# First attention: the first group's six stack loads issued by ScalarE in a queue of their own, in place of SyncE

### What does this kernel compute?

```python
q, k, v = heads(einsum('bsi,oi->bso', x, w_qkv) + b_qkv)   # 16 heads of 16
q, k = rope(q), rope(k)
scores = einsum('bhqd,bhkd->bhqk', q, k) * scale            # masked causally
ex = exp(scores - max(scores))
attn = ex / (sum(ex) + 1e-08)
out = einsum('bsi,oi->bso', heads_joined(einsum('bhqk,bhkd->bhqd', attn, v)), w_out) + b_out
x = layernorm(x + out)
```

### What was edited?

In the causal (first) attention ScalarE, after the exponentials of head 5, waits for the stores of q and k and for the scores of head 3, and issues the six loads of the first group in its own queue. SyncE no longer issues them; its first loads are now those of the second group, and the waits for the stores stand there. The transfers themselves, the semaphore that they raise and who waits for it are the same. The second attention keeps its order.

```diff
--- before.py
+++ after.py
@@ -480,6 +480,20 @@
                                 act.activation(probs[:, g % 2, j, c * S:c * S + width[c]], e_ps[:, e_bank(s, c), 0:width[c]],
                                                ACT.Exp, scale=SCALE).then_inc(e_exped, 1)
 
+                        if causal and s == 5 and exists(b + 1):
+
+                            act.wait_ge(q_written, (b + 2) * DMA)
+                            act.wait_ge(k_written, (b + 2) * DMA)
+                            if b == -1:
+                                act.wait_ge(const_made, CONSTS)
+                                act.wait_ge(ks_filled, 1)
+                            at(act, e_scored, (b * H + GH) * NE)
+                            for n, (rq, rk) in enumerate(((0, 0), (0, 1), (1, 0))):
+                                for dram, stack, r in ((q_dram, qs, rq), (k_dram, ks, rk)):
+                                    act.dma_start(stack[n * HD:(n + 1) * HD, 0:GH, :].bitcast(F32),
+                                                  dram[bass.ds(b + 1, 1), r, :, 0:GH, :].rearrange("o d h t -> (o d) h t")
+                                                  ).then_inc(stack_landed[0], DMA)
+
                         if s == 0 and exists(b + 1):
                             src = rot if causal else qf
 
@@ -796,10 +810,10 @@
                                 for n, r in enumerate((0, 1, 0)):
                                     sp.dma_start(ks[n * HD:(n + 1) * HD, 1 - par, :].bitcast(F32),
                                                  k_parts[:, r, :].bitcast(F32)).then_inc(ks_landed, DMA)
-                        if s in (5, 7, 11, 15) and exists(b + 1):
+                        if s in (5, 7, 11, 15)[1 if causal else 0:] and exists(b + 1):
 
                             gt = (5, 7, 11, 15).index(s)
-                            if gt == 0:
+                            if gt == (1 if causal else 0):
                                 sp.wait_ge(q_written, (b + 2) * DMA)
                                 if causal:
                                     sp.wait_ge(k_written, (b + 2) * DMA)
```

### What did one profiled run look like?

How to read it: one execution, slowest core, us unless ns; L and a number is a source line. 1 busy time by engine, 2 the same in 40 slices (tenths; PEclk the granted TensorE clock), 3 DMA queues, 4 the chain that set the end, 5 groups by cost and what they waited for, 6 DMA issues and landing times. The chain is left out here.

```text
span 3553.7 us, 60273 instructions
## 1 busy us (share of the span) xinstructions
PE 2931.3 (82%) x19160; PEld 2156.7 (61%) x19160; DVE 2217.0 (62%) x5293; ACT 1827.6 (51%) x3453; POOL 1562.8 (44%) x1720
## 2 busy tenths in 40 slices
PE   5999999999977664899999039999999999996575
PEld 4677777777655554899999014454554554446565
DVE  4666676767745446344444648778778777874476
ACT  2555555555543331566666326656656665662154
POOL 5464545555427777688887410111111011013456
PEclk9999999999988887899999559999999999995588
DMA  4656565656525556688888942322322322214432
GB/s 95 118 103 132 102 130 94 128 103 129 100 79 175 199 202 222 135 144 143 146 144 136 296 143 61 66 54 69 75 55 61 75 63 60 64 40 137 150 104 85
DMA packets 296877, 410.21 MB, mean 115 GB/s; under 512 B 37246, under 2 KB 243583, under 8 KB 287360
## 3 DMA queue, kind: packets, MB, share of 16 engines
q1 hardware_dynamic: 238592, 317.44, 37.6%
q0 software_dynamic: 57984, 88.91, 12.2%
HBM read 214.31 MB, written 189.27 MB: 114 GB/s over the span
## 5 line engine op out<-in xcount | busy, mean ns | idle before, releaser
L480 ACT ACTIVATE l_probs<-l_ps_exp 128x512 f32<-128x512 f32 (+1 forms) x1792 | 952.3, 568 | 721.3 <-PE l_ps_exp L342 718.4
L319 PE MATMUL l_ps_max<-l_k_stack,l_q_stack 126*128 126x512 f32 (+3 forms) x2048 | 769.8, 395 | 78.5 <-DVE l_row_max L658 25.7
L658 DVE TENSOR_REDUCE l_row_max<-l_ps_max 128x1 f32<-128x512 f32 x1024 | 681.4, 686 | 226.2 <-PE l_ps_max L319 209.4
L342 PE MATMUL l_ps_exp<-l_q_stack,l_k_stack 128*128 128x512 f32 (+3 forms) x2048 | 695.1, 381 | 11.0 <-ACT l_probs L480 10.3
L319 PEld LDWEIGHTS l_ps_max<-l_k_stack,l_q_stack 126*128 126x128 f32 x2048 | 393.5, 192 | 290.2 <-DVE l_row_max L658 193.4
L366 PE MATMUL l_ps_o<-l_probs,l_v_ones 128*32 128x512 f32 (+3 forms) x4096 | 466.3, 528 | 21.3 <-POOL l_probs L707 11.7
L342 PEld LDWEIGHTS l_ps_exp<-l_q_stack,l_k_stack 128*128 128x128 f32 x2048 | 371.2, 192 | 109.9 <-ACT l_probs L480 43.6
L734 POOL TENSOR_TENSOR l_x_residual<-l_x_residual,l_b_out 128x1024 f32<-128x1024 f32 x32 | 76.3, 2385 | 706.0 <-DMA l_x_residual<-x 706.0
L707 POOL TENSOR_SCALAR_AFFINE_SELECT l_probs<-l_probs 128x384 f32<-128x384 f32 (+1 forms) x512 | 197.6, 411 | 331.5 <-ACT l_probs L480 331.5
L1801 POOL DMA_INDIRECT e_sorted_rows<-e_x_rows,e_positions x256 | 278.0, 1086 | 99.7 <-issue 76.8
L2050 POOL DMA_INDIRECT e_sum<-e_y_tile,e_x_tile x181 | 281.1, 1553 | 65.7 <-issue 50.5
(11 more groups left out here) (315 smaller groups left out, 6833.3 us busy)
## 6 DMA issues: line engine op xcount, KB each, us to landing
l_q_stack<-l_q_stacked SPq DMA_DIRECT2D x384, 128.0 KB, 4.9
e_x_tile<-e_sorted_rows SPq DMA_DIRECT2D x272, 138.0 KB
l_q_stacked<-l_q_parts SPq DMA_DIRECT2D x32, 1024.0 KB, 5.8
l_k_stack<-l_k_stacked SPq DMA_DIRECT2D x192, 128.0 KB, 7.1
l_x_to_turn<-x SPq DMA_DIRECT2D x32, 512.0 KB, 5.3
l_k_stacked<-l_k_parts SPq DMA_DIRECT2D x16, 1024.0 KB, 4.9
l_x_residual<-x SPq DMA_DIRECT2D x32, 512.0 KB, 6.6
x<-l_y_out SPq DMA_DIRECT2D x32, 512.0 KB, 5.2
```

What stands on the lines that cost most here:

```text
L319: mm = pe.matmul(m_ps[:, m_bank(part), col:col + w], qs[0:MAX_ROW, hm, qb * P:(qb + 1) * P], kr, start=True, stop=not causal)
L342: mm = pe.matmul(e_ps[:, e_bank(s, bk), col:col + w], kr, qs[:, s, q0:S], start=True, stop=True)
L480: act.activation(probs[:, g % 2, j, c * S:c * S + width[c]], e_ps[:, e_bank(s, c), 0:width[c]], ACT.Exp, scale=SCALE).then_inc(e_exped, 1)
L658: dve.tensor_reduce(col, m_ps[:, m_bank(part), :], AX.X, ALU.max).then_inc(m_reduced, 1)
```

### What were the times without the change?

| | before |
|---|---|
| time, median of 3 runs (lowest to highest) | 3555.66 us (3554.28 to 3556.66) |
| the profiled execution: its own time, its span | 3555.5 us, 3553.7 us |
| busy share of the span: TensorE, VectorE, ScalarE, GpSimd | 82%, 62%, 51%, 44% |
| from 600 to 670 us: TensorE, VectorE, ScalarE, GpSimd busy | 66.27, 47.56, 40.07, 34.66 us of 70 |
| granted TensorE clock, 600 to 670 us | 1.00 |
| first group's six loads issued, in the sample near 640 us | 643.61 to 646.44 us |

### What was expected?

TensorE was taken to bound the first attention, with ScalarE mostly waiting for it. Some 15 us of waits for loads removed, less 6 us of ScalarE's time, gave 9 us gained: 3546.5 us, between 3538 and 3558.

### Faster or slower?

New time over old: 1.0037, so close to no change.

| | before | changed |
|---|---|---|
| time, median of 6 runs (lowest to highest) | 3554.97 us (3552.53 to 3557.32) | 3568.23 us (3564.12 to 3572.65) |
| ratio to before, 95% interval | | 1.0037 [1.0024, 1.0050] |
| the profiled execution: its own time, its span | 3555.5 us, 3553.7 us | 3564.12 us, 3562.4 us |
| last output of the first attention issued, in those profiles | 1041.67 us | 1047.18 us |

The kernel became slower by 13 us. The profiled execution of the changed kernel is the quickest of its six runs and shows 8.7 us of the 13. Of those, 5.5 us lie in the first attention; the other 3.2 us lie behind it, where the two programs are the same.

A forecast was written before the change was run, and what follows sets the result against it.

The forecast's parts named there:

- the wait for the stacks would go wholly: First attention, next sample's first head: TensorE's wait for the first group's loads, about 1.0 us per sample, some 15 us, vanishes.
- the store of k would hold the loads next: Store issued at 635.40 us lands about 640.2, a median 4.8 us later; loads can then start 3.3 us earlier.
- ScalarE's waiting and issuing would cost 0.4 us per sample, 6 us in all: After head 5, ScalarE's next exponential starts 1.3 us late; TensorE loses 0.1 us directly, 0.4 with knock-on delays and late stores.
- the change takes the row maxima out of the way: SyncE's wait for row maxima, which kept the first group's loads until 643.61 us, no longer delays those loads.
- 15 - 6 = 9 us gained: First attention: some 15 us of TensorE's waits for loads removed, less 6 us for ScalarE's time.
- the 15 samples of the steady part: Samples that overlap with one before, in the first attention; each was counted as waiting about 1.0 us for the loads.
- The strongest way to end slower: ScalarE held 2 us longer, TensorE stops about 2 us in 15 samples: 30 us against 15, about 3571 us; slower 0.16.

### Why was the prediction wrong?

The prediction was 3546.5 us, 9 us faster; measured were 3568.23 against 3554.97 us, 13 us slower.

**The main cause.** The loads were moved ahead of the row maxima of the third group, two transfers of 8 KB that the exponentials need at head 8. Before, SyncE sent these first and then 768 KB of loads; they landed in 1.8 to 2.7 us and TensorE never waited for them. With the loads in ScalarE's queue they are issued while the 768 KB are under way and land in 5.1 to 6.3 us, and TensorE waits 15.6 us for them in 13 samples. Of these, 8.0 us stand in place of another wait at the same head, and 7.6 us are new. With ScalarE's time and the start, both below, that used up the 13.1 us of waits for the stacks that the change took away. The cause was shown from both sides. With ScalarE issuing only the first head (192 KB), and SyncE the other three heads behind the row maxima, the waits for stacks and for row maxima were both gone between 200 and 1000 us and the kernel took 3547.75 against 3556.58 us, a ratio of 0.9970 [0.9957, 0.9983]. That kernel also leaves the start to SyncE, but with the start alone given back the changed kernel still took 3564.81 us, so the start is the smaller part. With SyncE itself issuing all six loads ahead of the row maxima, and nothing asked of ScalarE, TensorE waited 28.6 us for the row maxima and the ratio was 1.0056 [1.0036, 1.0076]. The Trainium skill's page "DMA: Bandwidth & Descriptors", section "Issuing engines are not separate DMA queues", says that transfers issued by different engines run on the same 16 DMA engines and interleave; the landing of 5.8 us in place of 1.8 agrees.

**Point by point.**

- That the wait for the stacks would go wholly: right, 13.1 us to no row between 200 and 1000 us.
- That the store of k would hold the loads next, landing in a median of 4.8 us: right, 4.7 us. In the sample near 640 us the loads started 2.1 us earlier against that store, not 3.3 us (its own figures, 643.61 and 640.2, give 3.4), since the store took 6.0 us there.
- That ScalarE's waiting and issuing would cost 0.4 us per sample, 6 us in all: a cost is shown, its size only within wide bounds. With that part added alone to the kernel before, by six transfers of 1 KB, it took 3564.88 against 3556.94 us, a ratio of 1.0020 [1.0006, 1.0034], so 7.9 us, although the waits for the stacks were 5.8 us shorter there. In the kernel of 3547.75 us, which pays it too, 13.1 us of waits went and 8.8 us were gained, which leaves 4.3 us. By estimate it is thus between 4 and 14 us.
- The step that failed is "the change takes the row maxima out of the way", and with it the sum "15 - 6 = 9 us gained". It saw the row maxima only as what held the loads up, and gave the loads' 768 KB no price for what else uses the DMA engines then. The term that it left out is the 15.6 us of waits above, of which 8.0 us take the place of waits for a split of the inputs that stood at the same head before.
- It looked at the 15 samples of the steady part and not at the start. There the first group had been first in SyncE's queue, and now shares the engines with SyncE's twelve loads of the next two groups: TensorE's wait for the first stacks became 11.8 us in one piece, where it had been 7.9 us in two, and after the start the changed kernel was 2.8 us behind. With the start's loads given back to SyncE this wait was 5.0 us. How much of the 13 us this is stays rough: kernels with the start of before reached the same store between 147.26 and 151.21 us, the two profiles of the changed kernel at 154.03 and 155.01 us.
- "The strongest way to end slower" had nearly the right time, 3571 us, by luck: its reason was that ScalarE is held 2 us longer and TensorE stops about 2 us for it in each sample. In the faster kernel of 3547.75 us TensorE waited 6.3 us for the exponentials between 200 and 1000 us, more than the 4.0 us of the changed kernel there, so waits for ScalarE don't make the difference.

**What stays open.** The waits alone don't add up to 13 us: between 200 and 1100 us those that grew or came (15.6, 3.9 and 3.1 us) exceed those that went (13.1 and 8.0 us) by 1.5 us, and the start adds 2.8; the profile shows 5.5 us in the first attention. The stretch behind it, the same program in all kernels, took between 2508.1 and 2516.8 us in the eight profiles, so the other 3.2 us need not come from the change. The lower clock, told below, doesn't fill the gap between these two profiles, since it came twice between 200 and 1000 us in both. It does count in other pairs. With SyncE issuing all six loads first, the last output of the first attention was issued 31.8 us later than in the kernel of 3547.75 us (1062.74 against 1030.96 us): TensorE's listed waits between 200 and 1000 us were 13.5 us longer in sum and the start 4.0 us, and seven spells at the lower clock, some 30 us in all against none in the faster one, cost by estimate 15 us, half of their length. Together that is close to the 31.8 us. What the clock costs in the median run wasn't measured. Nor was it tried which part of ScalarE's price is waiting for the store and which is issuing.

### What carries over to other kernels?

A queue is also an order of urgency. Before transfers are moved ahead or into a second queue, list everything that is in flight in those microseconds and what each small transfer's reader can wait: here 768 KB ahead of two transfers of 8 KB cost more than the wait that they were moved to remove. Move only the bytes that are needed first: 192 KB of the 768, with the start left as it was, brought the gain (0.9970), all of it a loss (1.0033), beside the same kernel before.

The start of a pipeline has to be thought through separately. A queue that serves the steady part well can let loads that were strictly first compete with those that have time.

### What did the runs show of the hardware?

Small transfers paid for other bytes in flight by several times their own duration: in single samples two of 8 KB took 1.8 us issued ahead of the stacks' loads, 5.8 us issued amid six of 128 KB in another queue, and as long (5.8 us) behind them in the same queue. By the page "DMA: Bandwidth & Descriptors" of the Trainium skill, section "Queues, rings and completion order", a transfer's semaphore increment lands only after every earlier write of that DMA engine, across its queues; that would make a small transfer wait for the large ones, but no run here tells it from plain sharing of the engines.

The granted TensorE clock fell to its lower level, 1.2 GHz (0.50), behind some waits of a TensorE that was otherwise nearly always busy. In the kernel with only the start given back to SyncE, two samples one after the other (stretch, length, busy us of TensorE, its weight loads, VectorE, ScalarE, GpSimd; granted clock, DMA share, GB/s):

```profile
448.70:508.90 60.20, 56.56 (x429) 42.68 (x429) 41.74 (x97) 34.70 (x66) 31.89 (x49) 1.00 0.58 116
508.90:571.40 62.50, 58.17 (x430) 43.57 (x430) 41.93 (x99) 34.80 (x66) 31.91 (x49) 0.97 0.58 112
```

The second has a wait of 1.63 us for row maxima that ended at 523.01 us, where the first had 0.2 us; it is 2.3 us longer, and TensorE is busy 1.6 us longer at the same work, while some shorter waits fell away. The kernel before shows it too, behind a wait of 1.92 us for the stacks:

```profile
586.00:589.50 3.50, 1.19 (x9) 0.98 (x9) 1.64 (x4) 1.36 (x3) 0.77 (x2) 0.92 0.92 119
589.50:595.00 5.50, 5.47 (x24) 3.82 (x25) 2.71 (x6) 1.42 (x3) 2.37 (x1) 0.50 1.08 168
```

So the wait of 1.63 us brought about as much again in slower work behind it. Between 200 and 1000 us two such drops lie in the kernel before (they last some 4 us, a few 7), two and three in the two profiles of the changed one, five in the one with the start given back, seven in the one with all six loads ahead of the row maxima in SyncE's queue, none in the one of 3547.75 us. Which waits bring one on is not settled: in profiles of the changed kernel a wait of 1.56 us was followed by a drop, one of 2.71 us was not.
